# Routing only the real rows of the last token tile in a GNN and mixture-of-experts kernel

### What does this kernel compute?

```python
x = x + _L0_ffn_ref(_layernorm(x, axis=-1)[None], ...)[0]   # likewise L1, L2, L3
...
gate_logits = xf @ Wg + bg
top_w, top_i = jax.lax.top_k(gate_logits, TOP_K)
top_w = jax.nn.softmax(top_w, axis=-1)
w_dense = jnp.sum(jax.nn.one_hot(top_i, E, dtype=xf.dtype) * top_w[..., None], axis=1)
for e in range(E):
    h = jax.nn.gelu(xf @ W1[e] + b1[e], approximate=False)
    out = out + w_dense[:, e:e + 1] * (h @ W2[e] + b2[e])
```

### What does the change do?

The bound in `routed_tiles` counts tokens in place of padded rows; the mask of the last tile is multiplied by a 0/1 column (column 53 of `before`, 1 for rows 0 to 52), so that its padding rows are not counted; and the scatters and gathers of the last tile address its first 53 rows alone. The padding rows of a gather's buffer keep what lay there.

```diff
 def routed_tiles(E):
-    tiles = (2 * NPAD + E * (TT - 1)) // TT
+    tiles = (2 * N + E * (TT - 1)) // TT
     return tiles + tiles % 2
...
+                                real = P if t + 1 < NT else LAST
                                 for c in range(2):
-                                    pool.indirect_dma_start(land[:, t % RING, c, :], None, YS,
-                                                            bass.IndirectOffsetOnAxis(SL[:, t, c:c + 1], 0)).then_inc(there[t % RING], 16)
+                                    pool.indirect_dma_start(land[0:real, t % RING, c, :], None, YS,
+                                                            bass.IndirectOffsetOnAxis(SL[0:real, t, c:c + 1], 0)).then_inc(there[t % RING], 16)
...
-                        nc.vector.tensor_tensor(mask[:, :, :], sel[:, 0, :, :], sel[:, 1, :, :], ALU.add).then_inc(masked, 1)
+                        link(nc.vector.tensor_tensor(mask[:, :, :], sel[:, 0, :, :], sel[:, 1, :, :], ALU.add))
+                        nc.vector.tensor_scalar(mask[:, NT - 1, :], mask[:, NT - 1, :], before[:, LAST:LAST + 1], None, ALU.mult).then_inc(masked, 1)
...
                         for t in range(NT):
+                            real = P if t + 1 < NT else LAST
                             for c in range(2):
-                                pool.indirect_dma_start(XS, bass.IndirectOffsetOnAxis(SL[:, t, c:c + 1], 0),
-                                                        XN[:, t, 0:D], None).then_inc(landed, 16)
+                                pool.indirect_dma_start(XS, bass.IndirectOffsetOnAxis(SL[0:real, t, c:c + 1], 0),
+                                                        XN[0:real, t, 0:D], None).then_inc(landed, 16)
...
```

More of the change, by code:

```diff
@@ L1497, in _ @@
                                 pool.wait_ge(done, t - RING + 1)
+                            real = P if t + 1 < NT else LAST
                             for c in range(2):
-                                pool.indirect_dma_start(got[:, t % RING, c, :], None, YS,
-                                                        bass.IndirectOffsetOnAxis(SL[:, t, c:c + 1], 0)).then_inc(there[t % RING], 16)
+                                pool.indirect_dma_start(got[0:real, t % RING, c, :], None, YS,
+                                                        bass.IndirectOffsetOnAxis(SL[0:real, t, c:c + 1], 0)).then_inc(there[t % RING], 16)
                     @block.vector
```

### What does the profiler show before the change?

The page is one execution under the profiler, slowest core; times in us unless marked ns, Lnnn a source line. Parts: engine busy times, 40 slices in busy tenths (PEclk is TensorE's granted clock), DMA queues, the critical chain, the costliest instruction groups (busy, mean ns, idle before and its releaser), DMA issues. The chain is left out here.

```text
span 6782.9 us, 110529 instructions
## 1 busy us (share of the span) xinstructions
PE 4729.1 (70%) x21790; PEld 3672.2 (54%) x21791; DVE 3532.8 (52%) x12604; ACT 2561.7 (38%) x8787; POOL 3596.3 (53%) x3655
## 2 busy tenths in 40 slices
PE   3976664777877787376777888838655565564995
PEld 2544443666666666254556788837433354343774
DVE  7998877135554555327886444421454445551001
ACT  1975551227997998124554211112200010011221
POOL 3007774026775776556774677740477667742002
PEclk8989996997887888598999555559877787776997
DMA  4003331553334334263332111125433423323444
GB/s 105 0 23 102 103 103 41 182 164 104 106 106 87 107 106 92 72 181 112 104 104 55 8 8 8 8 66 182 133 105 105 95 77 105 105 55 129 165 164 142
DMA packets 387761, 647.60 MB, mean 95 GB/s; under 512 B 86456, under 2 KB 268898, under 8 KB 386274
## 3 DMA queue, kind: packets, MB, share of 16 engines
q0 software_dynamic: 161120, 388.92, 22.7%
q1 hardware_dynamic: 226562, 257.78, 11.9%
HBM read 555.01 MB, written 91.42 MB: 95 GB/s over the span
## 5 line engine op out<-in xcount | busy, mean ns | idle before, releaser
L1054 PE MATMUL psM<-G,S 128*128 128x257 f32 (+3 forms) x6080 | 1926.0, 453 | 1004.5 <-DMA G<-table_ones,ids 609.7
L1054 PEld LDWEIGHTS psM<-G,S 128*128 128x128 f32 x6080 | 1319.1, 249 | 1431.7 <-issue 646.3
L1085 DVE TENSOR_TENSOR acc<-acc,psM 128x257 f32 (+3 forms) x3068 | 1152.0, 375 | 1003.3 <-PE psM L1054 821.5
L979 POOL DMA_INDIRECT G<-table_ones,ids x1248 | 1194.7, 957 | 789.6 <-ACT ids L926 435.0
L979 POOL DMA_INDIRECT G<-table_gat,ids x840 | 810.2, 965 | 268.3 <-issue 254.7
L937 ACT ACTIVATE G<-G 128x64 f32<-128x64 f32 x3360 | 824.6, 333 | 6.8
L979 POOL DMA_INDIRECT G<-table_ffn_gat,ids x548 | 521.9, 952 | 174.7 <-issue 141.1
L1460 DVE TENSOR_TENSOR ys<-psY,b2b 128x256 f32<-128x256 f32 x248 | 105.3, 425 | 909.9 <-PE psY L1407 909.9
L1396 PE MATMUL psH<-xT,w1s 128*128 128x256 f32 x2240 | 525.7, 387 | 31.5 <-ACT Ht L1437 31.3
L1407 PE MATMUL psY<-w2s,Ht 128*128 128x256 f32 x2240 | 514.4, 384 | 42.8 <-PE psH L1396 42.8
L1006 PEld LDWEIGHTS psE<-AD,St 128*128 128x128 f32 x2800 | 505.4, 261 | 26.9 <-issue 6.6
(11 more groups left out here) (338 smaller groups left out, 6381.7 us busy)
## 6 DMA issues: line engine op xcount, KB each, us to landing
xs<-rows_by_expert SPq DMA_DIRECT2D x128, 256.0 KB, 4.0
w1s<-in_L_ffn_W SPq DMA_DIRECT2D x32, 1024.0 KB, 7.2
w2s<-in_L_ffn_W SPq DMA_DIRECT2D x32, 1024.0 KB, 5.7
out_by_expert<-ys SPq DMA_DIRECT2D x124, 256.0 KB, 4.3
w1s<-in_L_ffn_W SPq DMA_DIRECT2D x60, 512.0 KB, 5.0
w2s<-in_L_ffn_W SPq DMA_DIRECT2D x60, 512.0 KB, 4.4
G<-table_ones,ids POOLq DMA_INDIRECT x1248, 2.8
G<-table_gat,ids POOLq DMA_INDIRECT x840
```

The costliest lines, as they stand in the source:

```text
L979: pool.indirect_dma_start(G[:, g, j, :], None, table, bass.IndirectOffsetOnAxis(ids[:, g, j:j + 1], 0)).then_inc(gathered[g], 16)
L1054: nc.tensor.matmul(psM[:, j, 0:W], S[:, g, j, :], G[:, g, j, :], start=True, stop=True).then_inc(summed, 1)
L1085: nc.vector.tensor_tensor(ab, ab, psM[:, n0 % EG, 0:W], ALU.add).then_inc(added, 1)
```

### How long did it take before?

| | before |
|---|---|
| median of 3 runs | 6782.25 us (6778.45 to 6785.87) |
| the profiled execution: its time, its span | 6784.66 us, 6782.9 us |
| granted TensorE clock, mean | 0.813 |
| busy: TensorE matmul, VectorE, ScalarE, GpSimd | 4729.1, 3532.8, 2561.7, 3596.3 us |
| scatters by expert (line 1279): count, busy | 200, 224.6 us |
| gathers of dense stages (line 612): count, busy | 150, 144.2 us |
| gathers of the last combine (line 1499): count, median | 50, 946 ns |

### Faster or slower?

Change in run time: +0.41%.

The median is 6809.64 us (6800.8 to 6812.77, 8 runs) against 6782.29 us (6771.62 to 6785.87, 8 runs) of the kernel before: a ratio of 1.0041 with a 95% interval of 1.003 to 1.0052. The profiled execution has a span of 6809.1 us, 26.2 us more than before. The granted clock is 0.81 against 0.813.

What follows compares the result with a forecast made beforehand. The prediction took the routing stages and combines as chains, not streams: 4 to 5 us off for shorter transfers, less 0.8 us of mask, some 4 us of 6782.25, giving 6778 us, 8 times in 10 between 6770 and 6787.

Steps and rivals of the forecast that it cites:

- The tiles: Expert loops: the new bound removes nothing, 32 tiles for eight experts and 28 for four, as before.
- The mask operation: In each route, between mask and TensorE: one added VectorE operation on 8 columns, 0.20 us each, about 0.8 us for four.
- The shorter transfers: Last two scatters of each route and gathers of each combine, 75 of 128 rows removed: 4 to 5 us off.
- wholly by rows: Upper end for the 16 shortened transfers: their time scales with the rows moved, 9.0 us off.
- mostly fixed: Lower end for the 16 shortened transfers: their time hardly depends on the rows, nearly nothing off.
- The middle: For the 16 shortened transfers, about half of the possible saving: 4 to 5 us off.
- The named way to the other side: Matmul stages, start shifted, meet a lower granted clock; rows save nothing: about 6800 us; slower by over 0.2%: chance 0.05.

### Why was the prediction wrong?

The forecast was 6778 us, between 6770 and 6787 and within 0.2% of the kernel before; measured were 6809.64 us.

**The main cause.** The change cuts the last tile's scatters and gathers to 53 rows, and a transfer of 53 rows is slower than one of 128: its packets go one behind the other, as on one DMA engine, in place of many at once. GpSimd needs about 1.58 us to issue it in place of 0.95, and the last gather of the kernel is used 7.75 us after its start in place of 2.79. With the same change at 56 rows the kernel took 6775.81 us, at 64 rows 6780.54 us, both like the kernel before (6778.6 us beside them); with the 53-row transfers and without the new mask operation it took 6811.71 us; and with 127 rows in those transfers, again without the mask operation, it took 6858.04 us.

| rows in a last-tile transfer | issue on GpSimd, us | last gather's start to its use, us | kernel, us | ratio to the kernel before |
|---|---|---|---|---|
| 128 (before) | 0.95 | 2.79 | 6778.6 | |
| 64 | 0.91 | 2.44 | 6780.54 | 1.0003 (0.9993 to 1.0013) |
| 56 | 0.92 | 2.50 | 6775.81 | 0.9994 (0.9985 to 1.0004) |
| 53, the change | 1.61 | 7.75 | 6809.64 (6782.29 beside it) | 1.0041 (1.003 to 1.0052) |
| 53, without the mask operation | 1.56 | 7.70 | 6811.71 | 1.0045 (1.0028 to 1.0062) |
| 127 | 2.54 | 10.92 | 6858.04 | 1.0114 (1.0097 to 1.0131) |

What sorts the rows of this table is not the size of the count but its divisors: 53 and 127 are prime, 56 is 14 x 4, 64 and 128 are multiples of 16. In the packet records the last gather's 53 rows move in thirteen packets of four rows and one of one row, which start one by one over 2.62 us, and 127 rows in 32 packets, one by one over 5.56 us. The 128 rows' 32 packets start within 0.64 us, and of the 14 packets of 56 rows up to twelve are under way at once.

The three counts that are fast are also multiples of 8, and no other count was run. What speaks for the divisor is the number of additional packets of at most 16 bytes: 15 x 14 = 210 for each transfer of 53 rows, 15 x 32 = 480 for each of 127, 2 x 1 for each of 56, none for 64. That is what comes out if 1, 1, 14 and 16 of the 16 engines move the rows, and each of the others gets a small packet for every packet of rows on one of them.

The Trainium skill, page DMA: Bandwidth & Descriptors, section Why a DMA increments its semaphore by 16 and not by 1, says that the number of engines is the largest one up to 16 that divides the slowest dimension of both sides, and gives 127 partitions as an example of a single engine. It names an exception for some direct copies that GpSimd issues. These runs agree with the rule for indirect transfers: 127 rows move in a single file and cost 10.92 us to the use where 128 cost 2.79, and the small packets at 56 rows, two for each transfer, fit 14 engines.

**The tiles.** The prediction said that the new bound in the tile formula leaves 32 tiles for eight experts and 28 for four, so that no tile is saved. Right: there are 248 evictions and 124 stores in the trace after, as before.

**The mask operation.** It was put at 0.20 us a route, 0.8 us in all. It costs 0.28 us from mask to counts, 1.1 us in all: slightly more, and no part of the result turns on it.

**The shorter transfers.** This is the step that failed. The prediction bounded the time of the 16 shortened transfers (the last two scatters of each of four routes, the last two gathers of each of four combines) between "wholly by rows", 9.0 us off, and "mostly fixed", nothing off, and took half. Both ends assume that fewer rows can't take longer. The sign was wrong. From the last but one scatter to the next stage's first load the four routes take 3.60, 3.70, 3.72 and 3.79 us longer (in the last 11.99 us in place of 8.20), 14.8 us in all; the last combine ends 5.6 us later (9.64 us in place of 4.04 from its last but one gather to the use); with 1.1 us of masks that makes 21.5 of the 26.2 us between the two spans. The other 4.7 us stay open. In the three combines that open a dense stage the last gather lands 3.8 to 5.5 us later, counted from the last but one, but most of that is hidden behind other work: from the same point to the next route's mask the three ways are 0.9 us longer in sum. The expert loops, from their first load to the first gather behind them, are 5.1 us longer in sum in these two profiles; but in the profile of the 56-row kernel, which is no slower than the kernel before, they are 4.3 us longer as well.

The trace before held a sign of it: the kernel's last store, a plain one of the same 53 rows, ends in 49 packets of one row that start one by one from 6779.624 to 6782.141 us, most of them 0.042 us apart.

The middle was too high as well: where the rows are spread, half the rows save 0.04 us of issue and 0.35 us on the last gather's way to the use (2.44 us in place of 2.79), so that even a well-cut transfer moved the time by nothing that these runs can measure.

**The named way to the other side.** A slower kernel was expected, if at all, from a lower clock, at about 6800 us. That size was near, but not the reason: the executions of the change show a mean granted clock of 0.809 to 0.811, those of the kernel before 0.809 to 0.813, and the loss is gone at 56 rows with the route's operations unchanged.

### What carries over to other kernels?

Before a partial tile's transfer is cut to its real rows, look at the divisors of the count: a few rows of padding (53 to 56 here) can be worth more than the bytes they cost, and a transfer that is one row short of 128 was the slowest of all. Where a chain ends with a transfer, read its time from issue to use and not only its bytes. And when a loop bound is changed, work the integer division out: here the new bound gave the old count.

### What was not expected of the hardware?

- The last indirect transfer of 127 rows, behind another such, holds GpSimd for 2.54 us and is used after 10.92 us, one of 128 for 0.95 and 2.79 us.
- The badly divided counts also bring many small packets: for each transfer of 53 rows 195 of 16 bytes and 15 of 4, for each of 127 rows 465 of 16 bytes and 15 of 12, for each of 56 rows two of 16, none for 64. That is 4 bytes for each row of a packet of rows. What they carry the trace doesn't say.
- The issue time follows the number of packets, small ones included, and not the rows: the median of the 16 transfers is 0.91 us for 64 rows (16 packets), 0.92 for 56 (16), 0.96 for 128 (32), 1.57 for 53 (224) and 2.55 for 127 (512). From 32 packets on this is 0.0032 to 0.0034 us for each further one. It is read from five counts; nothing was run that changes the packets alone.
- Of the 4.96 us that the last gather of 53 rows takes longer to its use, 2.0 us are the single file of its data (2.62 us from the first to the last data packet in place of 0.64) and 0.66 us the issue; the other 2.3 us lie between the issue and the first data packet. There the gather before it is still moving, with data packets up to 6800.100 us, and most small packets of the last gather start only from 6799.93 to 6800.51 us. Which of the two holds it back was not tried.
